# Attention and mixing kernel: the next batch's projection steps spread over four units, later mixing loads, and another way for the query bias

## The diff under test

`order()` puts the projection steps of the next batch at places weighted by `PREP_COST` over the batch's units, where they stood five steps apart; the last two (vT) and the placement of the keys come near the batch's end. The loads of the mixing layer (`load_second_part`) are issued after the first placement of maxima. The turned query bias goes through two matmuls into PSUM where it went through two DMAs. In the first batch VectorE splits key rounds 0, 1 and 3 and GpSimd round 2, on semaphores of their own, and the mask maxima stand at other places between.

```diff
@@ -50,7 +50,7 @@
 CTX_USED = PREP_AT["ctxT", CTX_ROUNDS - 1] + 1
 PLACED = 2 * 2 * TERMS * 16
 PIECE = TERMS * 16
-DVE_ROUNDS = 2
+DVE_ROUNDS = (0, 1, 3)
 DVE_MASKS = ((0, 0), (0, 1), (1, 0), (1, 1), (3, 1))
 ACT_MASKS = ((2, 0), (2, 1), (3, 0))
 
@@ -67,7 +67,8 @@
 UNIT = A_PER_UNIT
 TURN, LEAD = 8, 14
 EXP_LAG, MAX_LAG = 1.5, 1.5
-PREP_START, PREP_EVERY = 12, 5
+PREP_START, PREP_END = 7, 42
+PREP_COST = {"xT": 1, "ctxT": 1, "q": 4, "kv": 4}
 
 
 def order():
@@ -92,7 +93,7 @@
             add(UNIT * g + n + 0.5, "max", b, u, n)
         add(UNIT * (g + 1) + 2.1, "split_max", b, u, 0)
         add(UNIT * (g + 1) + TURN + 0.6, "turn", b, u, 0)
-        add(UNIT * max(g - 2, UNITS * b - 1) + LEAD + 12 if b else 16 + u, "v_copy", b, u, 0)
+        add(UNIT * max(g - 2, UNITS * b) + LEAD + 12 if b else 16 + u, "v_copy", b, u, 0)
         after = UNIT * (g + 1) + LEAD
         for t in range(ST):
             for j in range(E_PER_TILE):
@@ -102,23 +103,29 @@
         add(after + UNIT + 3 * E_PER_TILE - 0.04, "normal", b, u, 0)
 
     for b in range(B):
-        start = UNIT * (UNITS * b + 1)
-        add(start + UNIT * (UNITS - 1) + TURN + 0.7, "load_context", b + 2, 0, 0)
-        add(start + UNIT * UNITS + TURN + 0.7, "load_mask", b + 2, 0, 0)
+        start = UNIT * UNITS * b
+        add(start + UNIT * (UNITS + 1) + TURN + 0.7, "load_mask", b + 2, 0, 0)
         if b == B - 1:
             break
-        at = split_at = start + LEAD + PREP_START
+        first, last = start + PREP_START if b else UNIT + LEAD, start + UNIT * UNITS - PREP_END
+        q_at = first
+        projected = [n for n, (what, i) in enumerate(PREP) if what != "vT"]
+        for n in projected:
+            what, i = PREP[n]
+            at = beside_values(first + (last - first) * sum(PREP_COST[PREP[m][0]] for m in projected[1:n + 1]) /
+                               sum(PREP_COST[PREP[m][0]] for m in projected[1:]))
+            add(at, "prep", b + 1, 0, n)
+            q_at = at if what == "q" else q_at
+            if what in ("q", "kv"):
+                for k in range(5):
+                    add(at + 4 + 2 * k, "split", b + 1, 0, (what, 5 * i + k))
+            if (what, i) == ("ctxT", CTX_ROUNDS - 1):
+                add(at + 2, "load_context", b + 2, 0, 0)
+        for n in range(VT_ROUNDS):
+            add(beside_values(last + 14 + 8 * n), "prep", b + 1, 0, PREP_AT["vT", n])
         for k in range(2 * TERMS):
-            add(start + UNIT + TURN + 1 + 2 * k, "place", b + 1, 0, ("q", *divmod(k, TERMS)))
-            add(start + 2 * UNIT + TURN + 1 + 2 * k, "place", b + 1, 0, ("k", *divmod(k, TERMS)))
-        for n, (what, i) in enumerate(PREP):
-            add(beside_values(at), "prep", b + 1, 0, n)
-            if what in ("q", "kv"):
-                split_at = max(split_at, at + 4)
-                for k in range(5):
-                    add(split_at, "split", b + 1, 0, (what, 5 * i + k))
-                    split_at += 2
-            at += PREP_EVERY
+            add(max(start + 2 * UNIT - 20, q_at + 13) + 2 * k, "place", b + 1, 0, ("q", *divmod(k, TERMS)))
+            add(last + 12 + 2 * k, "place", b + 1, 0, ("k", *divmod(k, TERMS)))
     add(UNIT + TURN + 0.7, "load_turned", 0, 0, 0)
     for n in range(2):
         add(5.7 + 4 * n, "prep", 0, 0, PREP_AT["vT", n])
@@ -127,13 +134,17 @@
     for n in range(PREP_AT["vT", 0]):
         first.append(("prep", 0, 0, n))
         what, i = PREP[n]
+        if what == "q":
+            first += [("mask_max", 0, *part) for part in DVE_MASKS[0:2]]
         if what in ("q", "kv"):
             first += [("split", 0, 0, (what, 5 * i + k)) for k in range(5)]
         if what == "q":
             first += [("place", 0, 0, ("q", *divmod(k, TERMS))) for k in range(2 * TERMS)]
-            first += [("mask_max", 0, *part) for part in DVE_MASKS[0:2]]
-        if what == "kv" and i == DVE_ROUNDS - 1:
-            first += [("mask_max", 0, *part) for part in DVE_MASKS[2:]]
+            first.append(("mask_max", 0, *DVE_MASKS[2]))
+        if (what, i) == ("kv", 0):
+            first.append(("mask_max", 0, *DVE_MASKS[3]))
+        if (what, i) == ("kv", 2):
+            first.append(("mask_max", 0, *DVE_MASKS[4]))
     first += [("mask_sum", 0, *part) for part in ACT_MASKS]
     first += [("place", 0, u, ("k", *divmod(k, TERMS))) for u in range(UNITS) for k in range(2 * TERMS)]
     first += [(name, 0, 0, 0) for name in ("mask_any", "mask_count", "mask_flag")]
@@ -146,7 +157,7 @@
 
 
 FIRST, STEADY, STEADY_ACT, STEADY_DVE = order()
-FIRST_POOL = [item for item in FIRST if item[0] == "split" and item[3][0] == "kv" and item[3][1] >= 5 * DVE_ROUNDS]
+FIRST_POOL = [item for item in FIRST if item[0] == "split" and item[3][0] == "kv" and item[3][1] // 5 not in DVE_ROUNDS]
 FIRST_DVE = [item for item in FIRST if item not in FIRST_POOL]
 STEADY_POOL = [item for item in STEADY if item[0] in ("split_max", "v_copy", "split")]
 USERS = [item for item in FIRST + STEADY if item[0] in ("prep", "max", "turn", "normal", "mask_count")]
@@ -339,6 +351,11 @@
         wq_ready = sem("wq_ready")
         q_split = sem("q_split")
         k_split = sem("k_split")
+        k_split_first = sem("k_split_first")
+
+        def pool_splits(batch):
+
+            return 5 * (KV_ROUNDS * (batch + 1) - len(DVE_ROUNDS))
         operands_in = [sem(f"operands_in{n}") for n in range(2)]
         first_keys_in = [[sem(f"first_keys_in{u}{half}") for half in range(2)] for u in range(UNITS)]
 
@@ -380,7 +397,8 @@
                 else:
                     eng.wait_ge(k_clear, 1)
                     if u == 0:
-                        eng.wait_ge(k_split, 5 * KV_ROUNDS * (b + 1))
+                        eng.wait_ge(k_split, pool_splits(b))
+                        eng.wait_ge(k_split_first, 5 * len(DVE_ROUNDS))
                 if b == 1:
                     eng.wait_ge(mask_summed, len(ACT_MASKS))
                 if b > 1:
@@ -428,7 +446,6 @@
                         place(sp, b, u, *n)
                 sp.wait_ge(prep_done, CTX_USED)
                 load_context(1)
-                load_second_part(sp, held, loads_in, a)
                 for kind, b, u, n in STEADY:
                     if kind == "turn":
                         place_maxima(b, u)
@@ -441,6 +458,8 @@
                         load_mask(b)
                     elif kind == "load_turned":
                         sp.wait_ge(mask_summed, len(ACT_MASKS))
+                        sp.wait_ge(mask_maxed, len(DVE_MASKS))
+                        load_second_part(sp, held, loads_in, a)
                         load_turned(sp, held, loads_in, a)
                 sp.wait_ge(max_placed, 32 * UNITS * B)
                 for n, into in enumerate(operands_in):
@@ -512,7 +531,7 @@
                         full, part, done, at = q_f[:], q_part[:, k], q_split, 5 * batch
                     else:
                         lo, hi = BANK * i, min(BANK * (i + 1), S)
-                        full, part, done, at = kv_t[0:SPLIT, lo:hi], k_part[:, k, lo:hi], k_split, 5 * (KV_ROUNDS * batch + i)
+                        full, part, done, at = kv_t[0:SPLIT, lo:hi], k_part[:, k, lo:hi], k_split, (pool_splits(batch - 1) + 5 * i if batch else 0)
                     if step:
                         pool.wait_ge(done, at + step)
                     else:
@@ -523,8 +542,6 @@
                             for u in range(UNITS):
                                 for half in range(2):
                                     pool.wait_ge(first_keys_in[u][half], PIECE)
-                        if batch == 0 and i == DVE_ROUNDS:
-                            pool.wait_ge(k_split, 5 * DVE_ROUNDS)
                     if step % 2 == 0:
                         pool.tensor_copy(part, full).then_inc(done, 1)
                     else:
@@ -570,6 +587,10 @@
                 pe.wait_ge(const_ready, 1)
                 pe.wait_ge(weights_in, 48)
                 pe.wait_ge(wq_ready, 6)
+                pe.wait_ge(bias_turned, 2)
+                for half in range(CT):
+                    mm = pe.matmul(p_pv[:, half:half + 1], bq_p[:, half * P:(half + 1) * P], ones_col[0:1, :], start=True, stop=True)
+                mm.then_inc(bias_in_rows, 1)
 
                 def next_slot(*item):
 
@@ -697,6 +718,8 @@
                         pe.wait_ge(v_copied, UNITS * batch + u + 1)
                         if batch or u:
                             pe.wait_ge(pv_copied, UNITS * batch + u)
+                        else:
+                            pe.wait_ge(bias_scaled, 1)
                     for j in range(4):
                         mm = pe.matmul(p_pv[32 * j:32 * j + 32, :], v_aug[0:r, t, 2 * u + j // 2, :], probs[0:r, t_buf(u, t), j, :],
                                        start=(t == 0), stop=(t == ST - 1), tile_position=(0, 32 * j))
@@ -755,11 +778,8 @@
                                   allow_slow_non_contiguous=True).then_inc(bkv_in, 16)
```

(13 more changed lines are left out.)

## The computation

```python
# B=4, L=256, C=256, S=1601, 32 query heads, 8 key/value heads, head size 8
q = hidden_state @ Wq + bq
k = encoder_hidden_state @ Wk + bk
v = encoder_hidden_state @ Wv + bv
# reshaped to KVH=8 x GROUPS=4 heads
scores = jnp.einsum('bkgld,bksd->bkgls', q, k) * scale
scores = scores + encoder_attention_mask[:, :, None, :, :]
attn = jax.nn.softmax(scores, axis=-1)
out = jnp.einsum('bkgls,bksd->bkgld', attn, v)
...
x = out @ Wo + bo + hidden_state      # layer norm, then the mixing layer
```

## Where the time went without the edit

| what | value |
|---|---|
| median of three runs | 899.1 us |
| the profiled execution: its time, its span | 897.4 us, 897.4 us |
| TensorE busy | 750.8 us (84%) |
| VectorE busy | 710.0 us (79%) |
| ScalarE busy | 528.9 us (59%) |
| GpSimd busy | 184.9 us (21%) |
| row maxima on VectorE, x768 | 469.5 us busy |
| exponentials on ScalarE, x832 | 434.9 us busy |
| first row maximum's matmul, first exponential | at 48.36 us, 96.89 us |
| mean granted TensorE clock | 0.933 |

### Profiler output for the unedited kernel

The page is one execution under the profiler, slowest core; times in us unless marked ns, Lnnn a source line. Parts: engine busy times, 40 slices in busy tenths (PEclk is TensorE's granted clock), DMA queues, the critical chain, the costliest instruction groups (busy, mean ns, idle before and its releaser), DMA issues. The chain is left out here.

```text
span 897.4 us, 13143 instructions
## 1 busy us (share of the span) xinstructions
PE 750.8 (84%) x4751; PEld 311.2 (35%) x4751; DVE 710.0 (79%) x1251; ACT 528.9 (59%) x1033; POOL 184.9 (21%) x272
## 2 busy tenths in 40 slices
PE   2487699889899988999998898988768988966878
PEld 1221133222232222232322222222155666755666
DVE  4789577999977999987899999991056769858766
ACT  1400577888877888888788888888821221110132
POOL 3210044100024200024210000007023424443200
PEclk9855699999999999999999999999977999977999
DMA  8516302122202032011130000000000000000001
GB/s 303 130 39 197 97 1 36 23 35 86 76 1 37 2 56 87 20 56 26 12 44 14 1 3 1 1 2 2 1 1 0 1 1 0 1 1 0 1 0 48
DMA packets 26908, 32.33 MB, mean 36 GB/s; under 512 B 4301, under 2 KB 23770, under 8 KB 26842
## 3 DMA queue, kind: packets, MB, share of 16 engines
q1 hardware_dynamic: 26392, 31.47, 13.9%
q10 hardware_dynamic: 450, 0.00, 0.0%
HBM read 22.15 MB, written 1.05 MB: 26 GB/s over the span
## 5 line engine op out<-in xcount | busy, mean ns | idle before, releaser
L866 DVE TENSOR_REDUCE max_part<-p_ring 128x1 f32<-128x512 f32 x768 | 469.5, 683 | 45.5 <-PE p_ring L649 41.7
L805 ACT ACTIVATE probs<-p_sc 128x512 f32<-128x512 f32 (+1 forms) x832 | 434.9, 601 | 80.1 <-PE p_sc L681 79.1
L681 PE MATMUL p_sc<-q_t,k_t 51*128 51x512 bf16 (+1 forms) x832 | 250.6, 386 | 64.1 <-ACT probs L805 53.5
L649 PE MATMUL p_ring<-k_t,q_t 48*128 48x512 bf16 (+1 forms) x1024 | 265.3, 351 | 7.6 <-DMA k_t<-k_part 6.2
L701 PE MATMUL p_pv<-probs,v_aug 128*32 128x512 f32 (+1 forms) x1664 | 222.5, 607 | 0.1
L681 PEld LDWEIGHTS p_sc<-q_t,k_t 51*128 51x128 bf16 (+1 forms) x832 | 64.7, 95 | 347.1 <-ACT probs L805 283.0
L649 PEld LDWEIGHTS p_ring<-k_t,q_t 48*128 48x128 bf16 x1024 | 70.3, 95 | 39.7 <-DVE max_part L866 24.4
L490 POOL TENSOR_TENSOR max_split<-neg_max,zeros 128x16 bf16<-128x16 f32 x16 | 3.5, 220 | 281.2 <-DVE neg_max L876 281.2
L701 PEld LDWEIGHTS p_pv<-probs,v_aug 128*32 128x32 f32 (+1 forms) x1664 | 32.8, 108 | 47.7 <-issue 42.0
L1501 DVE TENSOR_TENSOR_SCAN states<-w_all,states,kv_in 128x256 f32<-128x256 f32 x64 | 48.6, 831 | 0.3
L886 DVE RECIPROCAL row_sum<-p_ring 128x16 f32<-128x16 f32 x16 | 4.1, 258 | 52.9 <-PE p_ring L712 52.9
(11 more groups left out here) (165 smaller groups left out, 713.4 us busy)
## 6 DMA issues: line engine op xcount, KB each, us to landing
mask<-in_mask_Bx1xSxS_ff_dram SPq DMA_DIRECT2D x4, 1601.0 KB, 9.3
ctx_nat<-in_ctx_dram SPq DMA_DIRECT2D x12, 512.0 KB, 6.3
k_t<-k_part SPq DMA_DIRECT2D x36, 100.1 KB
q_t<-q_part SPq DMA_DIRECT2D x48, 64.0 KB
probs<-in_mask_Bx1xSxS_ff_dram SPq DMA_DIRECT2D x1, 1601.0 KB, 18.0
w_nat<-in_mask_Bx1xSxS_ff_dram SPq DMA_DIRECT2D x1, 1601.0 KB, 20.9
k_t<-k_part SPq DMA_DIRECT2D x48, 25.0 KB
x_bat<-in_x_dram SPq DMA_DIRECT2D x4, 256.0 KB, 2.9
```

What stands on the lines that cost most here:

```text
L649: mm = pe.matmul(out[:, at:at + s1 - s0], q_t[rows, batch % 2, u, h, lt * P:(lt + 1) * P], k_t[rows, batch % 2, u, s0:s1], start=True, sto ...
L681: mm = pe.matmul(out, k_t[rows, batch % 2, u, t * P:t * P + r], q_t[rows, batch % 2, u, heads, :], start=True, stop=not masked)
L805: act.activation(probs[0:r, t_buf(u, t), score_tile(j), :], p_sc[0:r, e % SCORE_BUFFERS, :], ACT.Exp).then_inc(exp_done, 1)
L866: ins = dve.tensor_reduce(max_part[:, lt, half, hh, k:k + 1], sc, AX.X, ALU.max)
```

## On the chip

Change in run time: -1.2%.

The changed kernel takes 887.93 us (median; before 898.9 in the same runs). The ratio is 0.9875, 95% interval 0.9858 to 0.9893: 11.0 us less, where the forecast's sum had 32.

The account below looks back on a forecast made before the run. Three stretches decide: the start, the first scores, and a steady stage limited by VectorE without projections and TensorE with them. 7 + 9 + 16 = 32 us off 899.1 gives 867, stated as 868 us; range 856 to 881.

Parts of the forecast that it names:

- the start: Kernel start: query bias by matmul, GpSimd splitting one round without waiting for VectorE; VectorE ends near 35 to 36; 7 us off.
- the later mixing loads: First scores: maxima placement no longer queued behind mixing loads on SyncE, landing about 3 us after the copy; 9 us off.
- The steady stage: Batches with projections: some 10.7 us lost per batch, about 32 over three; spreading regains half, 16 us, first batch least.
- The forecast's own rival sentence: Spreading regains nothing, late keys stall TensorE 8 us at three batch starts, start's 16 us half lost: 915 us; slower 0.03.

## Afterwards

### Why the prediction was wrong

The forecast was 868 us, from a sum of 7 + 9 + 16 = 32 us less. Measured were 11.0 us less. The last maxima were joined 12.6 us earlier: some 4.7 from the start, some 8.2 from the later mixing loads, next to nothing from the spreading. Of these, 1.6 us were lost again behind them. The profiled execution of the changed kernel can't show where, for its clock was low there. With only the steps put back to their old places, the stage behind the last maxima took 291.1 us against 288.7 before, with a granted clock of 0.74 from 610 to 620 us, where the kernel before had 1.00.

**The later mixing loads: right.** The forecast gave 9 us to issuing the mixing layer's loads after the first placement of maxima, which had stood behind them in SyncE's queue. From the copied maxima to the first score matmul it took 12.7 us before and 4.5 after. With the loads alone put back it took 12.7 again, the kernel 897.05 us (ratio to before 0.996, against the changed kernel's 0.9875), and the last maxima came 8.28 us later. This is the main cause of the gain.

**The start: right in kind, 7 us forecast, 4.7 measured** (the first maximum's matmul went from 48.36 to 43.66 us). The query bias through a matmul let ScalarE go on at 10.84 us and not 19.26. In the other runs with the same start that matmul stood between 42.59 and 44.28, so the 4.7 is good to about 1 us; no run took the bias and the splits apart. The keys' last split then lay on VectorE, forecast to end at 35 to 36 us and ending at 37.5. It was idle 3.80 us until mask 0 had landed at 18.07, while the queries were ready at 15.8, since the mask maxima now stand ahead of their split. While GpSimd split its own round beside it, VectorE's casts took 0.65 and 1.20 us (0.42 alone) and its subtractions 0.98 (0.69 alone), about 1.6 us in all.

**The steady stage: the step that failed** was "TensorE has slack elsewhere ... I expect half of the 32 back": the forecast let TensorE's quiet stretches make up for the projection steps of the next batch once these were spread over all units, 16 us in all, and measured was nothing. A unit is the time from one join of its maxima to the next. A batch's four units took 13.1 us more than four without steps before (141.3 against 128.2; the forecast had counted 10.7) and 14 us more after (142.2). With the steps alone put back to their old places, the kernel took 888.3 us, the same as with them spread. By the joins, spreading gained 2.5 us in the first batch, which was to gain least, and lost 0.8 in each of the two others. The forecast's own rival sentence had one half right (spreading regains nothing) and the other wrong: no wait for the keys' late placement shows.

The cause is the depth of the ring, shown in the traces. TensorE's lead over VectorE, the score blocks made and not yet read, is held in four PSUM banks, one of which the step takes. Take the query step of the changed kernel at 210.31 us. TensorE has three blocks ahead, the first of them half read, so with the step's own bank all four are taken, and VectorE has work for 1.55 us. The step holds TensorE for 1.92 us, the value matmuls behind it for 1.00, and 0.46 us later VectorE has its next block: 3.38 us in all, so VectorE runs dry for 1.83 us. A lead that already fills the ring cannot be made longer by quiet time before the step, so the room of the quiet stretches can't be carried to it. Nor does it need long to come back. In the kernel before, the query step began 3 us after the step ahead of it, in the changed kernel 16 us after; both times VectorE had 1.55 us of work left and then ran dry for 1.83 us:

```profile
257.44 3.08 DVE L866 TENSOR_REDUCE max_part<-p_ring 128x1 f32<-128x512 f32 x5 [1.83 <-PE p_ring L649]
```

```profile
213.69 2.48 DVE L887 TENSOR_REDUCE max_part<-p_ring 128x1 f32<-128x512 f32 x4 [1.83 <-PE p_ring L670]
```

In the changed kernel VectorE waits 15 times in a batch, 13.5 us in all, which is nearly the whole loss: 7.4 us behind the four long steps, the rest, 0.18 to 0.92 us each, behind shorter ones.

Two runs bear it out, against the rival that only TensorE's pace is short. With the value matmuls cut to half their columns, TensorE's weight loads waited 7.2 us in one quiet unit for VectorE to free a bank, so TensorE had room there. Yet VectorE had only 1.73 us of work left at a long step, against 1.55, and still ran dry for 1.21 us; 0.43 of the 0.62 us gained is the values' shorter time and not a longer lead. A batch still lay 11.2 us above four quiet units, of which the clock took about 1.4. Shortening the exponentials to three quarters, which gives the loop through ScalarE room, left spread and unspread steps equal (872.03 and 872.65 us). A third run shows what helps, though it doesn't decide between the two: with the steps moved to before the fourth score tile, so that a score and a maximum come between step and values, the longest wait fell from 1.9 to 0.8 us, a batch from 142.2 to 138.0 us and the kernel to 878.28 us. Either VectorE's shorter waits or idle time of TensorE's that is usable only at that place gives this number.

A fifth bank for the ring was not tried. The Trainium skill, page "PSUM — Partial Sum Buffer", section "Specifications (TRN2)", gives 8 banks per partition; the kernel uses all eight (four for the ring, three for scores, one for values), so it would cost a score buffer. What that does, no run here shows.

### What to carry to other kernels

Before spreading lumps of work over a stretch with slack, ask what stores the slack: here, with in-order engines and a ring of buffers, it was the ring's depth. If one lump is longer than the work that the ring holds, the consumer runs dry once per lump, however long it was quiet before; cut the lumps or put other work between them. And look in a DMA queue for a small, urgent transfer that stands behind a batch of loads needed much later: here one moved line was worth 8 us.

### What the runs showed of the hardware

VectorE slowed beside GpSimd, as told above: a cast of 64x512 took 1.20 us beside GpSimd's subtraction and 0.42 alone. The Trainium skill, page "SBUF — State Buffer", section "SBUF: two separate sides", says that the two share a pair of ports, held by one of them for a whole instruction. The trace agrees in kind: GpSimd's subtraction, too, took 1.42 us there and 1.08 to 1.16 elsewhere. That one engine held the ports for a whole instruction, the rows don't show.

The granted clock of TensorE was 0.50 (1.2 GHz) from 50 to 75 us although the profile has it busy 24.21 of 25 us with row maxima alone; it rose once scores and values ran too (first score matmul at 83.31; clock 0.50 from 80 to 85 us, 0.96 from 85 to 90):

```profile
50.00:75.00 25.00, 24.21 (x57) 4.96 (x56) 24.93 (x45) 0.00 (x0) 2.57 (x5) 0.50 0.20 67
75.00:100.00 25.00, 22.73 (x127) 7.88 (x126) 21.40 (x37) 14.72 (x29) 2.67 (x7) 0.79 0.58 174
```

In the kernel before, whose first score matmul runs only at 96.24, the clock stood at 0.50 up to 100 us and at 1.00 from 105 to 110. What in the matmuls alone kept it low is not shown. With VectorE busy 24.93 us of that first stretch, the low clock cost nothing there. Later it can: in the profiled execution of the changed kernel the last attention unit ran at 0.50 from 610 us on, and from the last join of maxima to the last copy of values it took 57.9 us, against 41.4 in the kernel before, where the clock was 1.00 there.
